# Order of TensorE's work within a layer slot: mixing before the x transposes, scores in one run

### What is the reference?

```python
for i in range(6):
    x = attn_layer(shift_tokens(x), Wqkv[i], q_scale[i], k_scale[i], Wo[i]) + x
    x = ffn_layer(shift_tokens(x), ln_g[i], ln_b[i], W1[i], b1[i], W2[i], b2[i]) + x

def attn_layer(x, Wqkv, qs, ksc, Wo):        # 16 heads of 64, windows of 32
    q, k, v = split(x @ Wqkv)                # per head
    q, k = l2norm(q) * qs, l2norm(k) * ksc
    q = q * cos * scale + rotate_half(q) * sin * scale
    k = k * cos / scale + rotate_half(k) * sin / scale
    # each window of 32 queries sees its own 32 keys and the 32 before them
    sim = where(mask, -max, einsum(q, k2) * 8)
    return (softmax(sim) @ v2) @ Wo

def ffn_layer(x, g, b, W1, b1, W2, b2):      # 341 inner
    a, gate = split((layernorm(x) * g + b) @ W1 + b1)
    return a * gelu(gate) @ W2 + b2
```

### What does the change do?

It acts on TensorE's program alone. All scores of a tile now follow its masks as one run, where projection 0 stood between pairs 0 to 3 and pairs 4 to 7; and mixing moves from the end of the slot to directly behind the attended products, before the transposes of x and of its shifted copies. No instruction is added or removed, and every wait stays with its instruction.

```diff
-            def scores(i, t, pairs):
-
-                for q in pairs:
+            def scores(i, t):
+
+                for q in range(PAIRS):
...
-                if pairs[-1] == PAIRS - 1:
-                    last.then_inc(s_mm, 1)
+                last.then_inc(s_mm, 1)
...
                 for j in range(4):
                     if live(i, t, 2) and j == 0:
                         mask_scores(*lagged(i, t, 2))
-                        scores(*lagged(i, t, 2), (0, 1, 2, 3))
+                        scores(*lagged(i, t, 2))
                     if live(i):
                         project(i, t, j)
-                    if live(i, t, 2) and j == 0:
-                        scores(*lagged(i, t, 2), (4, 5, 6, 7))
...
                 if live(i, t, 4):
                     attend(*lagged(i, t, 4), f, fold)
+                if live(i, t, 3):
+                    mix(*lagged(i, t, 3))
                 if f:
                     pe.wait_ge(gtd, 3 * f[0] + f[1] + 1)
                 if t == 1:
...
                     if live(i, t, -1):
                         turn_x(*lagged(i, t, -1))
                     turn_windows(i, t)
-                if live(i, t, 3):
-                    mix(*lagged(i, t, 3))
```

### What did one profiled run look like?

How to read it: one execution, slowest core, us unless ns; L and a number is a source line. 1 busy time by engine, 2 the same in 40 slices (tenths; PEclk the granted TensorE clock), 3 DMA queues, 4 the chain that set the end, 5 groups by cost and what they waited for, 6 DMA issues and landing times. The chain is left out here.

```text
span 2097.6 us, 61517 instructions
## 1 busy us (share of the span) xinstructions
PE 1892.1 (90%) x23634; PEld 1268.4 (60%) x23634; DVE 1597.6 (76%) x3047; ACT 1619.1 (77%) x4069; POOL 1371.9 (65%) x2364
## 2 busy tenths in 40 slices
PE   5899999679999999999999999999999999999984
PEld 4456655446666666666666666666666666666662
DVE  5566777578888888787887778788788888878862
ACT  3676666267888888888888888888888888888884
POOL 0565565288777767777777766777666777777750
PEclk9899999899999999999999999999999999999998
DMA  4200000100001000010000010000100000000000
GB/s 126 76 1 1 1 1 1 42 2 6 4 17 49 7 2 7 17 48 5 4 7 17 7 43 7 7 17 2 48 7 7 4 16 7 7 7 2 7 7 25
DMA packets 53049, 35.20 MB, mean 17 GB/s; under 512 B 35716, under 2 KB 48392, under 8 KB 51992
## 3 DMA queue, kind: packets, MB, share of 16 engines
q1 hardware_dynamic: 50152, 29.00, 4.8%
q10 hardware_dynamic: 2608, 2.26, 0.3%
HBM read 23.88 MB, written 1.09 MB: 12 GB/s over the span
## 5 line engine op out<-in xcount | busy, mean ns | idle before, releaser
L1398 DVE TENSOR_TENSOR b_rot<-bank,tab 128x1024 f32<-128x1024 f32 x384 | 467.3, 1218 | 298.0 <-ACT b_sq L1276 290.1
L1543 POOL TENSOR_TENSOR b_qk<-b_rot 128x512 f32<-128x512 f32 x384 | 487.0, 1278 | 10.6 <-DVE b_rot L1398 9.9
L1304 ACT ACTIVATE b_pr<-bank,b_nb,b_rn 128x64 f32<-128x64 f32 x1536 | 460.5, 405 | 3.7 <-POOL b_nb L1580 2.6
L1079 PE MATMUL bank<-W,b_xT 128*128 128x512 f32 x768 | 403.9, 608 | 9.9 <-ACT b_xT L1262 1.6
L1152 PE MATMUL bank<-b_vo,b_zT 128*128 128x128 f32 x3072 | 363.5, 277 | 10.0 <-ACT b_gel L1312 3.4
L1152 PEld LDWEIGHTS bank<-b_vo,b_zT 128*128 128x128 f32 x3072 | 350.4, 192 | 25.2 <-issue 25.2
L1276 ACT ACTIVATE b_sq<-bank 128x512 f32<-128x512 f32 x384 | 229.8, 598 | 166.8 <-PE bank L1079 164.2
L1556 POOL TENSOR_TENSOR b_nt<-b_rn 128x32 f32<-128x32 f32 (+2 forms) x294 | 70.8, 241 | 353.0 <-DVE b_rn L1428 337.6
L1092 PEld LDWEIGHTS bank<-ident,b_qk 128*128 128x128 f32 x1536 | 185.1, 141 | 164.7 <-issue 149.1
L643 POOL TENSOR_TENSOR pr<-pr,rinv 128x128 f32<-128x128 f32 (+3 forms) x256 | 175.1, 721 | 141.5 <-DVE rinv L866 141.5
L1092 PE MATMUL bank<-ident,b_qk 128*128 128x128 f32 x1536 | 234.9, 275 | 5.8 <-POOL b_qk L1572 4.8
(11 more groups left out here) (175 smaller groups left out, 3046.4 us busy)
## 6 DMA issues: line engine op xcount, KB each, us to landing
W<-in_L_ffn_Wqkv SPq DMA_DIRECT2D x6, 1536.0 KB, 7.0
bias<-bias_rows SPq DMA_DIRECT2D x4, 1024.0 KB, 9.7
W<-in_L_ffn_Wo SPq DMA_DIRECT2D x6, 512.0 KB, 7.0
b_xs<-y SPq DMA_DIRECT2D x24, 128.0 KB
b_xs<-y SPq DMA_DIRECT2D x24, 127.0 KB
out<-x SPq DMA_DIRECT2D x4, 256.0 KB, 2.5
WF<-in_L_ffn_W SPq DMA_DIRECT2D x3, 341.0 KB
b_WF_odd<-in_L_ffn_W SPq DMA_DIRECT2D x3, 341.0 KB
```

Of the source, the lines that this page charges most:

```text
L1079: pe.matmul(PJ[j % 2][:, :], xT[:, WIN + t * P:WIN + (t + 1) * P], cols(W, i, WSZ, O_QKV + 512 * j, 512), start=True, stop=True).then_inc( ...
L1304: last = act.activation(pr[:, t % 2, q, e, :], SC[e][:, 2 * WIN * q:2 * WIN * (q + 1)], ACT.Exp, bias=nb[:, e, q:q + 1], scale=rn[:, t, h: ...
L1398: dve.tensor_tensor(rot2[:, j, :, :].rearrange("p k (h d) -> p k h d", d=DH), PJ[j % 2][:, :].rearrange("p (h d) -> p h d", d=DH).unsqueez ...
L1543: pool.tensor_tensor(halves(qk[:, t % 2, j, :]), halves(rot2[:, j, 0, :]), halves(rot2[:, j, 1, :])[:, :, ::-1, :], ALU.add).then_inc(adde ...
```

### What were the times without the change?

| | before |
|---|---|
| median of three runs | 2101.74 us |
| the profiled execution | 2099.42 us |
| its span | 2097.6 us |
| TensorE matmuls busy | 1892.1 us (90%) |
| TensorE weight loads busy | 1268.4 us (60%) |
| VectorE busy | 1597.6 us (76%) |
| ScalarE busy | 1619.1 us (77%) |
| GpSimd busy | 1371.9 us (65%) |
| granted TensorE clock, mean | 0.987 |

### What was predicted before the run?

TensorE together with ScalarE was taken to set the pace, with the t = 1 slots bound by TensorE itself. 2101.7 - 19 (one run of scores) + 12 (mixing in t = 1 slots) gave about 2095 us, between 2074 and 2117.

### Faster or slower?

The edit hardly moved the run time (+0.35%).

The changed kernel takes 2111.95 us (median of 13 runs, 2104.33 to 2115.55), the kernel before 2102.77 us (13 runs, 2097.97 to 2106.91). The ratio is 1.0035, with an interval of 1.0024 to 1.0045: 0.35% slower, where 0.3% faster was forecast.

What follows compares the result with a forecast made beforehand.

Steps and rivals of the forecast that it cites:

- TensorE and ScalarE share the loop: Layers' slots: masks wait for exponentials in 44 of 59, about 1.0 us each; work after the last head transpose is free.
- one run of scores saves two changes of tile size: Scores and projection 0: two changes between small and full tiles saved, 0.2 us a slot in 96 slots, 19 us less.
- the seams: Changes between small and full tiles around projection 0 inside the scores; two saved, estimated at 0.2 us a slot.
- the new place of the mixing lengthens the t = 1 slots by 0.5 us: t = 1 slots: mixing starts barely earlier, masks come some 0.5 us later; 24 such slots, 12 us more.
- the rival: Unbroken 128-record score run: sequencer runs dry nearly every slot, 0.3 us more each, about 2122 us; slower by over 0.2%: 0.29.
- The row with 0.62 us of idle time before scores: Inside a second half of scores, old order: the sequencer already ran dry for 0.62 us; cited as the rival's sign.
- the sum: Whole kernel: 2101.7 us, minus 19 for the run of scores, plus 12 for t = 1 slots, about 2095 us.

### Why was the prediction wrong?

The main cause: with all scores of a tile as one run, TensorE uses up its instructions faster than they are brought in. In 84 of the layers' 96 slots it waits 33.2 us for instructions instead of 7.3 us, and in six of those slots its clock falls to half behind the wait, which costs 8.6 us more. These 34.5 us exceed the 22.7 us by which the slots became shorter where there was no such wait. The run of scores alone shows it: with all scores as one run and the mixing left at the slot's end, the kernel took 2106.86 us (1.0025 of before), with 39.2 us of such waits. With the mixing moved alone such waits stayed at 6.3 us.

- **That TensorE and ScalarE share the loop, so that work behind the last head transpose is free in the slots t = 2, 3 and 0: right for t = 3 and t = 0 only.** With the mixing moved alone (2124.07 us in all), these two slots stayed at 16.63 and 16.62 us (16.65 and 16.64 before). The t = 2 slot grew by 0.60 us, because ScalarE's copies at the border from t = 1 came late and projection 0 waited for them. In the full change the scores ahead of projection 0 cover this.

- **That one run of scores saves two changes of tile size, 0.2 us a slot, 19 us in all: right in kind, too small.** With the run alone the slots without such a wait are 1.65 us shorter in four, 0.41 us each, 34.7 us in all. The scores' own busy time fell from 169.6 to 150.6 us in the two pages, although they are the same matmuls. Only the seams were priced, and they are the smaller part: the two halves are busy 0.86 us each, 1.72 us together, and the whole run, in a slot without a stop, 1.48 us; from the start of the scores to the end of both scores and projection 0 it is 2.87 us in the old order and 2.53 in the new, 0.34 us less, of which 0.10 are the seams. Why the halves take longer than the whole the runs do not show.

- **That the new place of the mixing lengthens the t = 1 slots by 0.5 us, 12 us in all: right.** The moved mixing added 0.48 us to them (17.92 against 17.44), both alone and on top of the run (17.49 against 17.01). In the changed kernel the attended products start at 1231.51 and last 3.74 us, and the rows behind them read:

```profile
1235.62 2.00 PE L1134 MATMUL bank<-b_pT,b_xw 32*128 32x512 f32 x16 [0.38 <-DVE b_pT L1473]
1237.56 0.33 PE L1062 MATMUL bank<-ident,y 128*128 128x128 f32 x1
1237.72 0.27 PE L1066 MATMUL bank<-ident,b_xT 128*128 128x128 f32 x1
1237.83 0.27 PE L1067 MATMUL bank<-ident,b_xT 128*128 128x128 f32 x1
1238.03 0.41 PE L1106 MATMUL bank<-masks,identb 32*32 32x512 bf16 x8
```

  Mixing waits for VectorE's transpose, the x transposes no longer fill that wait, and the masks come at once behind them: nothing is left to absorb it.

- **That running out of instructions was only the rival, at 2122 us, with the stops left as they were in the forecast itself: this is the step that failed.** The row with 0.62 us of idle time before scores, put down to issue, was read as an oddity of one slot. It was a rule: such a stop lay in 14 of the 84 slots. In both kernels one 16.4 KB packet of the instruction queue starts 2.2 to 3.0 us before TensorE goes on, and in the old order TensorE had spent 1.1 us of the time ahead of the stop in projection 0, which is two records long. With the projection out of the run's middle TensorE reaches the end of the block earlier (in the same slot 1.54 us behind the start of the masks instead of 2.89), and can go on no earlier (3.60 against 3.51 us behind it). So stops of 0.2 to 0.8 us became stops of mostly 1 to 2.4 us. That the stop hangs on the place in the instruction stream was shown by putting 128 instructions ahead of the layers: all stops moved to other slots. That it hangs on the number of instructions agrees with q and k in bf16, where the run has half the records and no stop was left. The rival had 0.3 us more in nearly every slot; it came out at 25.9 / 84 = 0.31 us in the mean, but as stops in 21 of the 84 slots, 1.6 us each (14 stops of 0.5 us before). That the mean agrees is luck; its mechanism was right, and its chance was set too low.

- **The clock was not in the sum at all.** Behind six of the longer stops the clock fell to 0.50 for about 3 us: in one, 2.23 us of wait became 3.93 us of slot. It did not fall behind all of them (a stop of 2.38 us in slot 20 and one of 2.04 us in slot 45 left it at 1.00), and the runs do not show what decides that. The kernel before loses some clock too: its profiled execution had 0.987, and other executions of it 0.980 to 0.988, against 0.976 to 0.984 for the changed kernel's (0.979 in the profiled one).

- **The balance.** From the run -34.7 us, from the mixing +12.0 (0.57 x 21), instruction waits +25.9, clock +8.6: +11.8 us, against 11.9 in the traces' 84 slots and 9.2 between the medians of the runs. It is the balance of one execution of each kernel, the slowest of 13 of the changed one (2115.55 us) and one of before with little loss of clock, so the clock's part between the medians may be smaller; that is not shown.

The Trainium skill says on the page "Runtime: NRT & Kernel Launch", section "Instruction fetch mechanics", that instructions come in blocks of 16 KiB (256 instructions) which the sequencer fetches through its own DMA queue while it executes, and that the cost of crossing a block is "mostly hidden". This case's trace agrees with the block (16.4 KB a packet) and with most crossings (191 packets in the changed kernel, 22 stops in its layers); it does not agree where the crossing comes behind 100 or more of the 128 score records of an unbroken run, where mostly 1 to 2.4 us are in the open.

The Trainium skill's page "TensorE: Matmul & The Clock Gate", section "What's actually happening", says that the clock is gated by how busy the engine was recently. The trace agrees in that the falls told of here came behind idle time, with 0.50 granted behind the 2.23 us stop; a longer stop of 2.38 us left the clock at 1.00.

### What carries over to other kernels?

Idle time of TensorE put down to "issue" in the middle of many tiny matmuls is a price, not noise: before making such a run longer or closing a gap in it, count its records against the size of a packet of the instruction queue, and look whether a long matmul that stands inside is what gives the next packet time to come. A break in the run of scores that costs 0.4 us a slot (34.7 us in 84 slots) was cheaper here than what came without it: 31.9 us more of stops, and some 16 us that are put down to the clock. And a reordering of one engine's program has two ends: what was filling another engine's lag there (here three transposes during VectorE's work) no longer does.

### What did the runs show of the hardware that was not expected?

- TensorE can run faster than its instructions come: 121 score matmuls with their weight loads ran in 1.42 us, and the next block could be used only 3.98 us after the masks' start (634.60 to 638.58 us), although its packet had moved at 635.66 us. The time from packet to going on was 2.2 to 3.0 us in all 37 stops of the two kernels.
- 128 extra instructions, once, about half a packet, moved every one of 21 stops to other slots. The kernel so shifted had 27.1 us of issue waits instead of 33.2, and four slots at a lower clock instead of six, so where the packets' borders fall moved some microseconds between these two traces. The medians, 2108.83 and 2111.95 us, lie within each other's spread (2098.39 to 2115.02 and 2104.33 to 2115.55).
- The clock can fall behind idle times that are short and split, and the idle times alone do not say when. With q and k in bf16 in the old order, waits of 0.98 and 0.65 us ahead of it were followed by a clock of 0.62 and then 0.52 over 4 us, in all t = 0 and t = 1 slots from slot 16 to slot 85; the t = 3 slots, with the same two waits, kept 1.00. The two slots that lost clock took 17.66 and 18.36 us, against 15.68 and 17.02 in the new order, which kept its full clock in most of them. It left the old order in bf16 only 0.2% faster than in float32, for half the score instructions.
